# Two attention layers run as one stream, with two probability buffers and no swap product for the values

## The diff under test

The two calls become one call with 32 slots, of which the first 16 are of the third layer. There are two probability buffers, so that two of the three score chunks of slot n+1 are computed and reduced while the probabilities of slot n are turned and multiplied. VectorE writes values across the halves itself (four tensor_tensor of 64 partitions a tile, as many as before), and the swap matrix, `vside`, the products with it and their ScalarE evictions are gone. Queries and keys are projected chunk by chunk in turn. The final scaling goes from VectorE to ScalarE. The products of probabilities and values alternate between the two halves of the output. `x` is loaded in two halves.

```diff
-def heads_pass(nc, sh, groups, layer, first_weight, x_in, x_out, adj_d, rowvec_d, colvec_d, beta_d):
+def heads_pass(nc, sh, groups, x_ins, x_outs, adj_d, rowvec_d, colvec_d, beta_d):
+    slots = 2 * groups
...
-        vside = sb("vside", [P, 2, PAIRS, HD])
-        prob = sb("prob", [P, KC, T, HP, S])
+        probs = [sb(f"prob{a}", [P, KC, T, HP, S]) for a in "ab"]
...
-            def sides(n, ts):
-                for t in ts:
...
-                    nc.tensor.matmul(pt[t % 2][:, 0:PAIRS * HD], sh.swap[:, :],
-                                     vside[:, t % 2, :, :].rearrange("p m f -> p (m f)"),
-                                     start=True, stop=True).then_inc(side_done, 1)
...
-                for b in range(2):
-                    rows = slice(S * b, S * b + S)
-                    for m in range(PAIRS):
+                for m in range(PAIRS):
+                    for b in range(2):
+                        rows = slice(S * b, S * b + S)
                         mm = nc.tensor.matmul(ot[t % 2][rows, 2 * m * HO:2 * (m + 1) * HO], probt[t % 2][:, m, rows],
...
+            chunk_scores(0, 0)
+            chunk_scores(0, 1)
+            for n in range(slots):
+                before, more = project(n - 1), n + 1 < slots
+                value(n, 0)
+                if before:
+                    outputs_turned(n - 1, range(0, 2))
+                value(n, 1)
+                if before:
+                    outputs_turned(n - 1, range(2, 4))
+                value(n, 2)
+                value(n, 3)
+                if more:
+                    rows_turned(n + 1, range(KC))
                 chunk_scores(n, 2)
...
+                if before:
...
+                    for t in range(T):
+                        result(n - 1, t)
...
+                if more:
+                    query_key(n + 1, 0)
+                    query_key(n + 1, 1)
+                probs_turned(n, 0)
+                if more:
+                    query_key(n + 1, 2)
+                    chunk_scores(n + 1, 0)
+                probs_turned(n, 1)
+                output(n, 0)
+                if more:
+                    query_key(n + 1, 3)
+                probs_turned(n, 2)
+                output(n, 1)
+                if more:
+                    query_key(n + 1, 4)
+                probs_turned(n, 3)
+                output(n, 2)
+                if more:
+                    chunk_scores(n + 1, 1)
+                    query_key(n + 1, 5)
+                output(n, 3)
...
+            def final_apply(n):
+                act.wait_ge(fb_done, n + 1)
+                for t in range(T):
+                    ins = nc.scalar.activation(z[n % 2][:, t, :], z[n % 2][:, t, :], ACT.Identity, scale=FR[:, t:t + 1],
+                                               bias=FB[:, t:t + 1])
+                ins.then_inc(y_done, 1)
...
+                for b in range(2):
+                    rows = slice(S * b, S * b + S)
+                    for p in range(2):
+                        ins = nc.vector.tensor_tensor(val[S * p:S * p + S, 2 * t + b, :, p, 0:HD], src[rows, :, p, :],
+                                                      bias[rows, :, p, :], ALU.add)
+                ins.then_inc(v_evac, 1)
...
-        heads_pass(nc, sh, groups, 2, 12, rows(mid[1]), rows(mid[2]), adj,
-                   [a[f"L2_gnn_{m}"].partition_broadcast(P) for m in ("bv", "bo")], None, None)
-        heads_pass(nc, sh, groups, 3, 16, rows(mid[2]), rows(a["out"]), adj,
-                   [a["L3_gnn_bv"].partition_broadcast(P)],
+        heads_pass(nc, sh, groups, [rows(mid[1]), rows(mid[2])], [rows(mid[2]), rows(a["out"])], adj,
+                   [a[name].partition_broadcast(P) for name in ("L2_gnn_bv", "L2_gnn_bo", "L3_gnn_bv")],
```

The loads of `x` for the next slot:

```diff
+            def load_x(n, half):
+                g, tiles = n % groups, slice(T // 2 * half, T // 2 * (half + 1))
+                if not project(n):
+                    sync.wait_ge(stored[g % 2], 16 * (g // 2 + 1))
+                sync.dma_start(x[n % 2][:, tiles, :], x_ins[n // groups][g][:, tiles, :]).then_inc(x_loaded[n % 2], 16)
...
+                        for half in range(2):
+                            sync.wait_ge(x_used, 2 * (n - 1) + half + 1)
+                            load_x(n + 1, half)
```

More of the change, by code:

```diff
@@ L1398, in heads_pass @@
         n_done = sem("n_done")
[L1399 to L1403, removed]
+        ot_done = sem("ot_done")
+        ohi_done = sem("ohi_done")
+        olo_done = sem("olo_done")
+        w_done = sem("w_done")
+        w_evac = sem("w_evac")
         x_used = sem("x_used")
@@ L1406, in heads_pass @@
         fpow_done = sem("fpow_done")
+        fb_done = sem("fb_done")
         y_done = sem("y_done")
         dve_steps = sem("dve_steps")
-        final_steps = sem("final_steps")
-        mask_steps = None if project else sem("mask_steps")
         block = ctx.enter_context(nc.Block())
[L1414 to L1419, removed]
@@ new lines, in store @@
+            def store(n):
+                sync.wait_ge(y_done, n + 1)
+                sync.dma_start(x_outs[n // groups][n % groups], z[n % 2][:, :, :]).then_inc(stored[n % 2], 16)
+            for half in range(2):
+                load_x(0, half)
+            load_adj(0)
+            for k in range(3):
+                sync.dma_start(rowvec[:, k, :], rowvec_d[k]).then_inc(vec_in, 16)
+            for half in range(2):
+                load_x(1, half)
+            load_adj(1)
+            for k in range(2):
+                sync.dma_start(colvec[:, k, :], colvec_d[k], allow_slow_non_contiguous=True).then_inc(col_in, 16)
@@ new lines, in _ @@
+            sync.dma_start(beta[:, :], beta_d).then_inc(col_in, 16)
+            load_weights(sh, sync, 15, 19)
+            for n in range(slots):
+                if n:
+                    if n + 1 < slots:
+                        sync.wait_ge(t_done, KC * n)
+                        for half in range(2):
+                            sync.wait_ge(x_used, 2 * (n - 1) + half + 1)
+                            load_x(n + 1, half)
+                        sync.wait_ge(s_evac, UNITS * n)
+                        load_adj(n + 1)
+                    store(n - 1)
@@ L1475, in rows_transposed, with query_key @@
                     mm.then_inc(t_done, 1)
-            def products(out, terms):
+            def query_key(n, k):
+                w, m = weight(n, k % 2), k // 2
+                if k >= 2:
+                    pe.wait_ge(qk_evac, 2 * KC * n + k - 1)
+                    pe.wait_ge(kd_evac, KC * n + (k - 1) // 2)
+                elif project(n - 2):
+                    pe.wait_ge(w_evac, T * (n - 2) + 3 + k)
+                else:
+                    pe.wait_ge(v_evac, max(T * (n - 1) + 3 + k, 0))
+                for c in range(KC):
+                    if k == 0:
+                        pe.wait_ge(lo_done, KC * n + c + 1)
+                    for j, (ww, hh) in enumerate(((sh.whi[w], hhi), (sh.whi[w], hlo), (sh.wlo[w], hhi))):
+                        mm = nc.tensor.matmul(ring[k % 2][:, :], ww[:, c, m * P:(m + 1) * P], hh[:, c, :],
+                                              start=(c == 0 and j == 0), stop=(c == KC - 1 and j == 2))
+                mm.then_inc(qk_done, 1)
@@ L1478, in products, with row_major @@
+            def row_major(hi, lo, w, out):
+                terms = [(hh(c), ww[:, c, :]) for hh, ww in ((hi, sh.whi[w]), (hi, sh.wlo[w]), (lo, sh.whi[w]))
+                         for c in range(KC)]
                 for j, (lhs, rhs) in enumerate(terms):
@@ L1519, in sides, with value @@
-            def sides(n, ts):
-                for t in ts:
-                    if project and t == 0:
-                        pe.wait_ge(olo_done, T * n)
-                    pe.wait_ge(v_evac, T * n + t + 1)
-                    if t >= 2:
-                        pe.wait_ge(side_evac, T * n + t - 1)
-                    nc.tensor.matmul(pt[t % 2][:, 0:PAIRS * HD], sh.swap[:, :],
-                                     vside[:, t % 2, :, :].rearrange("p m f -> p (m f)"),
-                                     start=True, stop=True).then_inc(side_done, 1)
+            def value(n, t):
+                if t < 2:
+                    pe.wait_ge(qk_evac, 2 * KC * n + 5 + t)
+                    pe.wait_ge(kd_evac, KC * (n + 1))
+                else:
+                    pe.wait_ge(v_evac, T * n + t - 1)
+                rows = slice(t * P, (t + 1) * P)
+                row_major(lambda c: hhi[:, c, rows], lambda c: hlo[:, c, rows], weight(n, 2), ring[t % 2][:, 0:D])\
+                    .then_inc(v_done, 1)
@@ L1546, in probs_transposed @@
                         pe.wait_ge(pt_evac, 2 * (T * n + t) - 1 + half)
+                    elif n + 1 < slots:
+                        pe.wait_ge(lo_done, KC * (n + 1) + half + 1)
+                    else:
+                        pe.wait_ge(pt_evac, 2 * T * n)
                     for j in range(PAIRS // 2):
@@ L1623, in _, with result @@
-            slots(pe, body)
```

(257 more changed lines are left out.)

437 lines of the change are left out of this document (124 added, 313 removed).

## The program it belongs to

```python
def _L2_gnn_ref(x, encoding_bias, Wq, Wk, Wv, bv, Wo, bo):
    q = (x @ Wq.T).reshape(B, N, NUM_HEADS, HEAD)
    k = (x @ Wk.T).reshape(B, N, NUM_HEADS, HEAD)
    v = (x @ Wv.T + bv).reshape(B, N, NUM_HEADS, HEAD)
    a = jnp.einsum('bnhd,bmhd->bhnm', q, k) * SCALE + encoding_bias[:, None, :, :]
    pad_mask = jnp.all(a == 0, axis=-1)
    a = jnp.where(pad_mask[..., None], -jnp.inf, a)
    a = jnp.nan_to_num(jax.nn.softmax(a, axis=-1))
    o = jnp.einsum('bhnm,bmhd->bnhd', a, v).reshape(B, N, HIDDEN)
    return o @ Wo.T + bo

def _L3_gnn_ref(input_graph, adj, Wq, bq, Wk, bk, Wv, bv, beta):
    q = _split_heads(input_graph @ Wq + bq)
    k = _split_heads(input_graph @ Wk + bk)
    v = _split_heads(input_graph @ Wv + bv)
    scores = jnp.einsum('bhqd,bhkd->bhqk', q, k) / sqrt(HD) + beta * adj_e
    probs = jax.nn.softmax(jnp.where(adj_e > 0, scores, -9e15), axis=-1)
    return jnp.einsum('bhqk,bhkd->bhqd', probs, v) ...
```

## The kernel as it stood

| | before |
|---|---|
| median time | 3087.94 us |
| profiled execution, its own time | 3087.28 us |
| its span | 3085.2 us |
| PE busy | 2926.5 us (95%) |
| DVE busy | 2301.9 us (75%) |
| ACT busy | 1155.7 us (37%) |
| POOL busy | 1375.3 us (45%) |

### Its profile

How to read it: one execution, slowest core, us unless ns; L and a number is a source line. 1 busy time by engine, 2 the same in 40 slices (tenths; PEclk the granted TensorE clock), 3 DMA queues, 4 the chain that set the end, 5 groups by cost and what they waited for, 6 DMA issues and landing times. The chain is left out here.

```text
span 3085.2 us, 57599 instructions
## 1 busy us (share of the span) xinstructions
PE 2926.5 (95%) x22080; PEld 2491.0 (81%) x22080; DVE 2301.9 (75%) x5311; ACT 1155.7 (37%) x2369; POOL 1375.3 (45%) x1207
## 2 busy tenths in 40 slices
PE   8999999999599999999999599999999789999997
PEld 7988888889488888888887488888888677888886
DVE  6788888888557766766775688888888667777777
ACT  3344443444322222222222234434443234444443
POOL 6755576556465555555554232222222212332233
PEclk9999999999799999999999799999999999999998
DMA  5121121111211101100110111101111011111111
GB/s 141 31 68 47 50 62 58 61 47 54 87 54 49 39 25 35 49 29 25 45 49 11 55 51 45 45 23 45 45 33 36 34 37 45 46 45 46 56 45 44
DMA packets 134641, 145.98 MB, mean 47 GB/s; under 512 B 56800, under 2 KB 132320, under 8 KB 134368
## 3 DMA queue, kind: packets, MB, share of 16 engines
q1 hardware_dynamic: 134368, 142.31, 14.9%
HBM read 91.96 MB, written 50.33 MB: 46 GB/s over the span
## 5 line engine op out<-in xcount | busy, mean ns | idle before, releaser
L1908 POOL TENSOR_TENSOR l_prob<-l_prob,l_mx 128x512 f32<-128x512 f32 x192 | 200.7, 1045 | 774.9 <-DVE l_mx L1745 774.9
L1135 DVE TENSOR_TENSOR l_val<-l_ring,l_vec 64x384 f32<-64x384 f32 x512 | 284.6, 556 | 75.6 <-PE l_ring L950 68.7
L950 PE MATMUL l_ring<-whi,l_hhi 128*128 128x384 f32 x1152 | 272.8, 345 | 5.8 <-POOL wlo L79 5.8
L950 PE MATMUL l_ring<-wlo,l_hhi 128*128 128x384 f32 x1152 | 263.4, 336 | 0.0
L950 PE MATMUL l_ring<-whi,l_hlo 128*128 128x384 f32 x1152 | 263.3, 336 | 0.0
L1499 PE MATMUL l_ring<-l_hhi,whi 128*128 128x512 f32 x576 | 234.9, 408 | 9.5 <-DVE l_hlo L1725 9.2
L680 POOL TENSOR_TENSOR l_hlo<-l_hf,l_hhi 128x512 fp32r<-128x512 f32 x96 | 128.5, 1362 | 256.0 <-DVE l_hhi L477 256.0
L1499 PE MATMUL l_ring<-l_hlo,whi 128*128 128x512 f32 x576 | 228.8, 397 | 0.0
L1499 PE MATMUL l_ring<-l_hhi,wlo 128*128 128x512 f32 x576 | 228.8, 397 | 0.0
L445 ACT ACTIVATE l_mt<-l_ring 128x512 f32<-128x512 f32 x192 | 115.2, 600 | 292.0 <-PE l_ring L345 292.0
L950 PEld LDWEIGHTS l_ring<-whi,l_hhi 128*128 128x128 f32 x1152 | 200.7, 189 | 24.6 <-issue 18.6
(11 more groups left out here) (211 smaller groups left out, 7050.2 us busy)
## 6 DMA issues: line engine op xcount, KB each, us to landing
l_hf<-xt SPq DMA_DIRECT2D x16, 864.0 KB, 5.5
l_x<-x SPq DMA_DIRECT2D x16, 768.0 KB, 4.5
x<-l_za SPq DMA_DIRECT2D x16, 768.0 KB, 4.5
x<-l_zb SPq DMA_DIRECT2D x16, 768.0 KB, 3.6
l_xa<-x SPq DMA_DIRECT2D x16, 768.0 KB, 4.9
l_xb<-x SPq DMA_DIRECT2D x16, 768.0 KB, 6.5
x<-l_zfa SPq DMA_DIRECT2D x8, 768.0 KB, 3.5
x<-l_zfb SPq DMA_DIRECT2D x8, 768.0 KB, 4.3
```

The costliest lines, as they stand in the source:

```text
L950: mm = nc.tensor.matmul(ring[k % RING][:, 0:D], hh[:, c, first:first + P], ww[:, c, :], start=(j == 0), stop=(j == len(terms) - 1))
L1135: ins = nc.vector.tensor_tensor(val[half, (g + b) % GRAPHS, 0:D], ring[k % RING][half, 0:D], bias[half, :], ALU.add)
L1908: nc.gpsimd.tensor_tensor(row, row, mx[:, c, ts, :].rearrange("p t h -> p (t h)").unsqueeze(2) .broadcast_to([P, 2 * HP, S]), ALU.subtract)\
```

## Measured

Change in run time: -1.7%.

The changed kernel takes 3035.51 us (3032.97 to 3039.2), beside 3088.06 us for the kernel before in the same rounds: a ratio of 0.983, interval 0.9813 to 0.9847, or 52.6 us less. The forecast was 2984 us with a range of 2925 to 3035 us. The direction is right, half of the forecast gain is there, and the time lies just outside the range. The profiled execution took 3039.2 us, its span is 3037.1 us.

A forecast was written before the change was run, and what follows sets the result against it. TensorE was taken to bound both attention layers as long as VectorE keeps up. Gains of 50 + 14 + 28 + 30 less 18 us gave 104 us off 3088 us, so 2984 us, range 2925 to 3035 us.

The forecast's parts named there:

- Swap products: Both attention layers: removing 128 products with the swap matrix from TensorE's list, at an estimated 0.39 us each, gives 50 us.
- The short waits around them: Both attention layers: TensorE's waits tied to the removed products, 7.9 and 6.6 us, go too, some 14 us.
- The border: Between the two layers: one stream removes 24 us of TensorE idle time and some 4 us of slow clock, 28 us.
- The alternation: Products with the values: alternating halves saves up to 0.020 us on each of 3072 records, 62 us; half counted, 30 us.
- New waits: Slots of both layers: busier VectorE and a later load cost about half a microsecond a slot, 18 us taken off.
- The late load of `x` in the fourth layer: Next slot's rows are turned earlier while their load awaits the previous slot's residual; in the 18 us; chance of slower 0.04.

## Afterwards

### Why the prediction was half right

The main cause of the measured outcome: the gain of 52.6 us is that of letting the products of probabilities and values alternate between the two halves. With that order of loops put back the changed kernel took 3088.06 us, as long as the kernel before, and the kernel before with this order alone took 3043.6 us, 44.8 us less. So all other edits together add 8 us to that. They shorten the border of the layers by 33 us in the run with the old order, where the slots of the two layers are 28 us longer than before and the start and the end 6 us longer. The slots are longer because TensorE now waits for VectorE in every one of them.

- That TensorE bounds both layers as long as VectorE keeps up was true of the kernel before (655 of 669 us busy) and not of the changed one (620 of 669 us): VectorE did not keep up.
- Swap products, forecast at 50 us: sized somewhat too high. The timeline of before has 0.33 us from the start of one to the next product (2108.01 to 2108.34 us), an estimated 42 us for 128. The short waits around them, forecast at 14 us, did go (15.9 us).
- The border, forecast at 28 us: right, and a little low. The three slots around it took 37.7 us less, of which about 3 us is the gain of any slot.
- The alternation, forecast at 30 us, half of a bound of 62 us: the step was right and was sized too low. It measured 44.8 us alone and 52.6 us in the changed kernel. 48 records of the profile (24 products) took 2.49 us one half after the other and 1.63 us in turn, an estimated 55 us for all 3072. The Trainium skill says in "TensorEngine Tiling (Array Packing)", Tiling Modes, that different tiles of the array load weights and multiply in parallel, and its section Overview promises up to twofold speed for a dimension of 64. The trace agrees in kind, with a factor of 1.5.
- New waits, taken off at 18 us for 32 slots: this is the term that failed. The waits of TensorE in the two layers went from about 24 us to 86.4 us, 62 us more, where the forecast (14 us saved, 18 us new) had 4 us more. The waits for the last key copies alone, which are new, are 59.8 us. The forecast had read VectorE's share of busy time, 82%, as room. But the share is a mean. VectorE had a full half slot, from the scores of chunk 1 to the results of the slot before, 22.2 us with 0.7 us of pauses in it, and idle time in the other half, where it waits 3.0 us for scores. Leaving out one reduction of 685 ns, six times a slot of the third layer, on VectorE alone took 41.0 us off the kernel (2994.49 us), some 10 us of it slow clock, while putting 1.9 us a slot back on VectorE in the other half cost nothing (3033.21 us).
- The late load of `x` in the fourth layer, named as the second new wait: it did not come. No slot of the changed kernel waits for it; 27.2 us of waiting for a load stand at the start alone, as 27.6 us did before.
- Two small terms were missing: 5.6 us at the start, since two score chunks and their reductions now come ahead of the first slot, and some 10 us of slow clock. A pause of 2.5 us is followed in six slots by a stretch at the lower level, and the slot then takes 45.1 to 46.8 us instead of 43.9 us. Before, no steady slot had one.

With these sizes the sum is an estimated 42 (swap products) + 35 (border) + 55 (alternation) - 62 (waits) - 6 (start) - 10 (slow clock) = 54 us, close to the 52.6 us measured. The single stream and the removal of the swap products were not taken back alone in any run, so their two terms rest on the traces only.

Was it then the wait itself that cost the time, one that is wider than the bank needs? Only in part. In the changed kernel the first value projection of a slot waits for VectorE's key copies, though it writes a bank that they do not read. With that wait left to the second projection alone the kernel took 2997.85 us, 37.7 us less: the fourth layer got back 1.2 us of its pause of 1.5 us (35.7 to 34.5 us a slot), the third 0.8 us of 2.5 us, and the slow clock went. In the third VectorE's list stood behind the wait and took its place. With the reduction left out as well TensorE was busy for 598.6 of 600 us in the third layer, a slot there took 40.87 us and the kernel 2961.82 us. The forecast of 2984 us was the time of a kernel whose TensorE hardly waits, and of the kernels here only this one, with both edits, got below it.

### What to carry to other kernels

Before counting time taken from the busiest engine as gain, walk through one slot and find the stretches in which another engine's list runs without a pause from one handover to the next; that engine's mean share (82% here) does not show them. Work is best moved out of such a stretch, and moving it out of another one (the final scaling here) bought nothing. An order of loops that lets neighbouring small products use different halves of the array is a small edit that is worth trying alone and first, and a wait on a buffer should name only the readers of that buffer.

### What the runs showed of the hardware

Sets of twelve float32 products with 64 columns of weights and 66 columns of data ran 1.5 times as fast when neighbours wrote different halves of the output partitions (1.63 us against 2.49 us for 48 records), with the same instructions in another order. And pauses of 2.5 us of TensorE between long busy stretches were followed by the lower clock in six of fifteen cases, with a mean of 0.72 from 1834 to 1846 us in the longest. With the old order of products the pauses were 2.0 us and eight of fifteen slots had the lower clock in part. Pauses of 1.5 us in the fourth layer, and of 1.3 us in the third with the reduction left out, left their stages at 1.00.
